# Copying the experts' weights to bf16 tables in DRAM during the attention

**Profile.** One profiled execution on the slowest core, in us unless ns is written; L12 is line 12 of the kernel. 1 busy time (PEld: TensorE's weight loads), 2 busy tenths in 40 slices (PEclk: granted clock), 3 DMA queues, 4 the chain that ended last, 5 costly groups with the idle time before them and its releaser, 6 DMA issues.

```text
span 2102.5 us, 25892 instructions; the slowest of 8 cores (2038.2 to 2102.5 us)
## 1 busy us (share of the span) xinstructions
PE 1615.3 (77%) x8578; PEld 754.0 (36%) x8578; DVE 664.0 (32%) x1027; ACT 459.5 (22%) x672; POOL 568.7 (27%) x603
## 2 busy tenths in 40 slices
PE   4640798968997274999987766847989979994797
PEld 2320343434443132444432222313434434441343
DVE  4330122212222012666755435401222212221255
ACT  1110122212222021332353330101222212221100
POOL 2144022312323021333340123340322223332122
PEclk9775899989999587999998988978999989997899
DMA  7739559898888898333350123396499996869497
GB/s 193 248 92 208 98 124 198 171 186 170 190 187 172 173 202 232 142 133 138 121 131 31 62 69 110 88 222 121 99 194 205 190 203 158 186 144 197 153 275 272
DMA packets 112095, 341.05 MB, mean 162 GB/s; under 512 B 36320, under 2 KB 36320, under 8 KB 98144
## 3 DMA queue, kind: packets, MB, share of 16 engines
q0 software_dynamic: 61424, 191.00, 48.0%
q1 hardware_dynamic: 44352, 135.81, 18.8%
q10 hardware_dynamic: 6192, 12.58, 2.0%
HBM read 765.01 MB, written 104.86 MB: 414 GB/s over the span
## 4 chain that ended last, share of the span: by engine, by line
PE 46%; DMA 29%; DVE 6%; issue 6%; another core or an unknown queue 5%; POOL 4%; ACT 2%; ACTq 1%; DVEq 0%; SPq 0%; POOLq 0%
DMA wdn<-WdA,idx 11%; PE pb L290 9%; PE pb L295 8%; PE pb L340 7%; PE pb L324 6%; PE pb L318 6%; DMA out<-xin 4%; DMA yg<-y_d,posi 4%; DMA wup<-WuA,idx 3%; DMA ss<-Ss_d 3%; PE pb L387 3%; DMA x1r<-x_d 2%; PE pb L306 2%; POOL xs_d L1125 1%
## 5 line engine op out<-in xcount | busy, mean ns | idle before, releaser
L290 PE MATMUL pb<-xnT,ss 128*128 128x512 bf16 x1024 | 258.7, 398 | 114.0 <-DMA ss<-Ss_d 100.2
L295 PE MATMUL pb<-xnT,ss 128*128 128x512 bf16 x1024 | 249.6, 388 | 24.2 <-DVE hsh L753 24.2
L318 PE MATMUL pb<-wgt,xgT 128*128 128x512 bf16 x768 | 188.9, 390 | 80.0 <-DMA wgt<-WgA,idx 77.0
L753 DVE TENSOR_TENSOR hsh<-ssg,pb 128x512 bf16<-128x512 bf16 x128 | 88.0, 688 | 488.3 <-PE pb L295 441.2
L387 PE MATMUL pb<-wsd,hsh 128*128 128x512 bf16 x1024 | 228.4, 383 | 11.6 <-DVE xin L912 10.5
L324 PE MATMUL pb<-wup,xgT 128*128 128x512 bf16 x768 | 194.8, 399 | 39.8 <-DMA wup<-WuA,idx 39.8
L340 PE MATMUL pb<-wdn,hT 128*128 128x512 bf16 x768 | 196.0, 401 | 28.5 <-DMA wdn<-WdA,idx 28.5
L1101 POOL DMA_INDIRECT wgt<-WgA,idx x96 | 96.2, 1002 | 432.5 <-PE pb L318 411.5
L870 DVE TENSOR_TENSOR ht<-sg,pb 128x512 bf16<-128x512 bf16 x96 | 66.0, 688 | 383.0 <-PE pb L324 369.3
L290 PEld LDWEIGHTS pb<-xnT,ss 128*128 128x128 bf16 x1024 | 99.8, 102 | 227.6 <-issue 135.9
L614 ACT ACTIVATE ssg<-pb 128x512 bf16<-128x512 f32 x128 | 76.4, 597 | 470.2 <-PE pb L290 367.4
(11 more groups left out here) (145 smaller groups left out, 1649.5 us busy)
## 6 DMA issues: line engine op xcount, KB each, us to landing
y_d<-ysb SPq DMA_DIRECT2D x96, 512.0 KB
xg<-xs_d SPq DMA_DIRECT2D x96, 256.0 KB
xin<-x_in SPq DMA_DIRECT2D x32, 512.0 KB, 5.1
ss<-Ss_d POOLq DMA_DIRECT2D x32, 512.0 KB, 17.7
xs_d<-zt ACTq DMA_DIRECT2D x3, 4096.0 KB, 30.1
wsd<-Wsd_d POOLq DMA_DIRECT2D x2, 4096.0 KB, 47.4
x_d<-xin SPq DMA_DIRECT2D x16, 512.0 KB, 2.6
x1r<-x_d SPq DMA_DIRECT2D x16, 512.0 KB, 4.0
```

What stands on the lines that cost most here:

```text
L290: m = e.matmul(pb[6][:, :], ss[j % 4][:, ch(kc)], xnT[:, kc, t * 512:(t + 1) * 512], start=(kc == 0), stop=(kc == KC - 1))
L295: m = e.matmul(pb[7][:, :], ss[j % 4][:, ch(8 + kc)], xnT[:, kc, t * 512:(t + 1) * 512], start=(kc == 0), stop=(kc == KC - 1))
L318: m = e.matmul(pb[0][:, :], xgT[p % 2][:, kc, :], half(wgt[l], kc), start=(kc == 0), stop=(kc == KC - 1))
L753: e.tensor_mul(hsh[:, j, t * 512:(t + 1) * 512], ssg[:, :], pb[7][:, :]).then_inc(s_hs, 1)
```

**Starting point.**

| what | before |
|---|---|
| time, median of 3 | 2101.9 us (2098.94 to 2109.3) |
| profiled execution | 2104.05 us |
| its span, slowest core (core 0) | 2102.5 us (cores 2038.2 to 2102.5 us) |
| TensorE busy | 1615.3 us, 77% |
| GpSimd busy | 568.7 us, 27% |
| software queue q0 | 191.00 MB, 48.0% of 16 engines' span |
| HBM read, written | 765.01 MB, 104.86 MB |
| chain of waits: TensorE, DMA | 46%, 29% |

**Reference program.**

```python
x = x + 0.5 * ffn(layernorm(x))
x = x + attn(layernorm(x))
x = x + 0.5 * ffn(layernorm(x))

def ffn(x):     # 16 experts, hidden 512, top 2 of 16; shared expert of hidden 2048
    scores, inds = top_k(softmax(x @ Wg.T), 2); scores = scores / sum(scores)
    y = sum over the 2 chosen e of score_e * (silu(x @ We_gate[e].T) * (x @ We_up[e].T)) @ We_down[e].T
    return y + sigmoid(x @ Wsg.T) * ((silu(x @ Ws_gate.T) * (x @ Ws_up.T)) @ Ws_down.T)
```

**Change tried.** Three bf16 tables in DRAM are added, one for each float32 table. GpSimd's program issues 48 DMAs, each from 128 rows of a float32 table (2 MB) to 128 rows of a bf16 table (1 MB): one in each of 16 chunks of the loop that combines and makes keys and values, and two in each of 16 chunks of the outputs' loop. Before its first weight gather the second dispatch waits until all 48 have landed. The gathers of the second feed-forward read the bf16 tables; those of the first read the float32 tables as before.

```diff
+    Wg16 = nc.dram_tensor("Wg16", [NEXP * 128, 4096], BF16)
+    Wu16 = nc.dram_tensor("Wu16", [NEXP * 128, 4096], BF16)
+    Wd16 = nc.dram_tensor("Wd16", [NEXP * 128, 4096], BF16)
...
-                fetch(wgt[l], WgA, blk(p), d_gt[l])
+                fetch(wgt[l], Wg16 if f else WgA, blk(p), d_gt[l])
...
-                fetch(wup[l], WuA, blk(p), d_up[l])
+                fetch(wup[l], Wu16 if f else WuA, blk(p), d_up[l])
...
-                fetch(wdn[l], WdA, blk(p), d_dn[l])
+                fetch(wdn[l], Wd16 if f else WdA, blk(p), d_dn[l])
+
+            def convert(i):
+                r = slice((i % 16) * 128, (i % 16) * 128 + 128)
+                dst, src = ((Wg16, WgA), (Wu16, WuA), (Wd16, WdA))[i // 16]
+                e.dma_start(dst[r, :], src[r, :]).then_inc(d_cv, 16)
...
                 if f == 1:
                     e.wait_ge(s_o, 32)
                     e.wait_ge(s_q, 32)
+                    e.wait_ge(d_cv, 16 * 48)
                 load_gate(f, 0)
...
             for c in range(NCH):
                 for q in (2 * c + 3, 2 * c + 4):
                     if q < 32:
                         gather(0, q)
                 if c + 1 < NCH:
                     rstd(1, c + 1)
+                convert(c)
                 if c:
                     kacc(c - 1)
...
             for c in range(NCH):
                 rstd(2, c)
                 if c + 3 < NCH:
                     resid_bias(c + 3)
+                convert(16 + 2 * c)
+                convert(17 + 2 * c)
             blocks(1)
```

More of the change, by code:

```diff
@@ L188, in build @@
         d_ss, d_gt, d_up, d_dn = sems("d_ss", 4), sems("d_gt", 3), sems("d_up", 3), sems("d_dn", 3)
+        d_cv = sem("d_cv")
         d_wsd, d_wk, d_wv, d_wq, d_wo = sem("d_wsd"), sem("d_wk"), sem("d_wv"), sem("d_wq"), sem("d_wo")
```

**After the run.** Slower: a run takes 5.6% more time than it did.

The changed kernel took 1.0561 times as long as the kernel before (95% interval 1.0527 to 1.0595): slower by 5.6%, about 118 us. Its profiled execution took 2221.3 us, against 2104.1 us before.

What follows compares the result with a forecast made beforehand. Copies were taken to fill nearly all free DMA time in the attention, so what stands behind them matters: 2102 + 120 + 105 - 110 = 2217, so about 2215 us, range 2110 to 2340.

Steps and rivals of the forecast that it cites:

- The gain: Second feed-forward: half-size gathers remove most of the 117 us of waits at three down-weight transfers, saving 110 us.
- The loop of keys and values: First loop: each chunk's next gather from `y_d` waits about 8 us behind a copy on its queue, 120 us lost.
- Outputs and dispatch: Output loop's 32 copies overfill DMA time, slowing `x1r` loads and delaying dispatch's scatters and first gathers: about 105 us lost.
- The way to the other side: Attention's copies vanish into idle DMA time, nearly all 117 us of weight waits gained: near 1990 us; faster given 0.12.
- The price of the copies as a whole: Attention: losses of 120 us in the first loop and 105 us in outputs and dispatch, 225 us together.

**Why the forecast of the total held, though its terms did not.**

The forecast was 2215 us, in a range of 2110 to 2340, with slower at 84%; the profiled execution took 2221 us, and the kernel became 1.056 times as long. Direction and total were right. Of the three terms two were too large and one too small, and the errors cancelled: that the total came this close was luck.

The main cause of the measured outcome: in the loop of the outputs two copies are issued just ahead of each reload of `x1r`, and these reloads, one after the other, are the loop's chain. A reload landed 16 to 17 us after its issue instead of 4, and the stage of queries and outputs went from 240 to 355 us: 115 us, as much as the whole net loss of 117 us. With these 32 copies left out the reloads took 3.9 us, the stage 236 us, and the kernel 1.004 times the time before (1.0004 to 1.0076).

- *The gain, forecast at 110 us.* The step that failed was to read the lengths of three down-weight transfers on the chain of waits (117 us in all) as time to be won. TensorE worked through much of them: its idle time that ended with a weight gather in the second feed-forward was 61 us, and the blocks became 62 us shorter (522 to 461 us). Of these, 44 us are less idle time of any kind, and 17.5 us are matmuls at a higher granted clock (0.99 instead of 0.93), which the forecast did not name. With the copies kept but unused, the kernel took 1.1007 times the time before instead of 1.0561, which puts the gain of the small gathers at about 94 us: 58 us in the blocks, and 28 us in routing and dispatch, where the first gathers hold up less; the forecast did not name these either.
- *The loop of keys and values, forecast at 120 us: 45 us measured.* That the gather waits behind the copy in their common queue was right: in the chunks of the changed kernel the gather's first piece moved when the copy's last one ended, within 0.8 us (records of core 1). The size was off. The forecast added a copy's 8 us in full to each of 15 chunks. But the copy is issued 3 us before the gather, and its time from issue to landing overlaps with the gather's own 5.5 us; over the loop VectorE idled 38 us more for the gathers (58 to 96). Another 9 us or so are the norm, held up by a GpSimd addition that the copy's issue delayed (3.14 us instead of 2.48). With the copy issued just behind the gathers instead, the loop fell from 274 to 248 us against 229 before. So 25 us belong to the order and some 20 us remain.
- *Outputs and dispatch, forecast at 105 us: 131 us measured (115 and 16).* The forecast named the slower `x1r` loads and the backlog before the dispatch, but took its number from the total of DMA time against the room. What the trace shows is that each load on the chain, behind the first of a quarter, paid for the two copies just ahead of it. The backlog is not small, as 16 us would suggest: GpSimd waited 36 us for the last copies before its first weight gather, and the shorter gathers gave back part of it. With the copies kept but read by nothing the two stages lost 165 us (121 and 44).
- *The way to the other side, that copies vanish into idle DMA time.* It did not happen. The DMA share of this stretch was low before, but a low share does not mean that a transfer on the chain finds nothing ahead of it.
- The price of the copies as a whole, 225 us by forecast, was about 212 us when nothing read them.

**What to carry to other kernels.**

Before a bulk transfer is put into "idle" DMA time, look for short loads that a loop waits for one by one. Here what was issued just ahead of each of them counted, though it was on another queue, and not the average share: two copies 3 us ahead made 16 us of a 4 us load. A transfer's length on the chain of waits is not what can be won from it: 117 us stood there, and that stage won 62. The idle time of the engine that waits for it comes closer but is no bound, since other waits and the granted clock changed too: on core 4 it was 20 us, and 35 us were won. And a transfer may be put behind the urgent one in the program's order: in the loop of keys and values that alone gave back 25 us of 45. For the larger loss, in the loop of the outputs, it was not tried.

**What the runs showed of the hardware.**

- A copy of 2 MB float32 to 1 MB bf16 within DRAM, on all 8 cores at once, landed in 8.5 us, and two in a row in 16 to 19: about 3.1 MB read and written in 8.5 us, some 370 GB/s a core. The Trainium skill's "DMA: Bandwidth & Descriptors", section "Specifications", puts the memory's limit for one core at about 358 GB/s. The measured rate, reads and writes added, is slightly above that figure; what limits a copy no run here shows.
- A 512 KB load on SyncE's queue, issued 3 us behind two such copies of GpSimd's queue, took 16 to 17 us instead of 4; with copies in pieces of 4 KB instead of 32 KB still 14.3 us. The load's own 4 KB pieces took 0.16 to 0.17 us each in both, as without copies; it waited between them. The Trainium skill's "DMA: Bandwidth & Descriptors", section "Queues, rings and completion order", says that each DMA engine goes round its queues packet by packet. The trace agrees: with copies in 4 KB pieces, 119 to 186 of them started between the first and the last of a load's 128 pieces. It gained only about 2 us by the smaller pieces, because its first piece still began 5.4 to 7.2 us after the issue, against 6.6 to 8.3.
- How a copy's access pattern is written sets its speed: with an outermost dimension of 4 or 2 in place of 128 rows the same bytes kept the DMA share at 3 and 2 tenths, mostly 4 and 2 copy pieces moved at once instead of 16, and the loop of keys and values took 500 and 757 us instead of 274.
- VectorE's norm of a 128x1024 chunk took 0.81 us where only a copy's issue on GpSimd ran beside it (twice in the changed kernel, at 846.0 and 1032.4 us), 2.48 where GpSimd's addition of 128x1024 float32 (2.1 us) had begun 0.2 us before it, and 3.14 where that addition began 0.45 us after it. In the last two it ended 0.55 to 0.57 us after the addition, so it was the addition that held it up, and the copy's issue only moved the addition.
